# Neighbourhood attention read column by column, a tail with split half-precision products, and a copy and two reduces moved in global attention

**Profile.** How to read it: one execution, slowest core, us unless ns; L and a number is a source line. 1 busy time by engine, 2 the same in 40 slices (tenths; PEclk the granted TensorE clock), 3 DMA queues, 4 the chain that set the end, 5 groups by cost and what they waited for, 6 DMA issues and landing times. The chain is left out here.

```text
span 5641.5 us, 143623 instructions
## 1 busy us (share of the span) xinstructions
PE 4714.4 (84%) x48485; PEld 3114.0 (55%) x48485; DVE 3655.5 (65%) x7064; ACT 3772.6 (67%) x5790; POOL 2394.1 (42%) x3014
## 2 busy tenths in 40 slices
PE   6567887998684565787995879999999999999997
PEld 4355665776351343565673536665666666666665
DVE  5567883121211555786443678888888888888883
ACT  5467884442120674787672549998999899989993
POOL 4322222221000342333332736666666666666664
PEclk9788998999677777898996979999999999999999
DMA  4445443111536334554224740101010101010105
GB/s 138 142 105 117 104 87 84 48 55 56 143 64 177 121 119 107 126 118 111 75 74 123 239 102 0 39 0 39 0 39 0 39 0 39 0 39 0 38 0 190
DMA packets 561343, 436.80 MB, mean 77 GB/s; under 512 B 225947, under 2 KB 541469, under 8 KB 548893
## 3 DMA queue, kind: packets, MB, share of 16 engines
q1 hardware_dynamic: 561053, 432.94, 29.8%
HBM read 273.11 MB, written 159.74 MB: 77 GB/s over the span
## 5 line engine op out<-in xcount | busy, mean ns | idle before, releaser
L594 POOL TENSOR_TENSOR ga_p_lo<-ga_p,ga_p_hi 128x512 f16<-128x512 f32 x1281 | 1461.4, 1158 | 804.8 <-DVE ga_p_lo L755 728.1
L736 DVE TENSOR_REDUCE ga_part_max<-ga_mx 128x1 f32<-128x512 f32 x2096 | 1378.0, 686 | 170.5 <-PE ga_mx L610 158.5
L705 ACT ACTIVATE ga_p<-ga_st 128x1024 f32<-128x1024 f32 x1027 | 1051.7, 1024 | 243.5 <-PE ga_st L628 183.6
L708 ACT ACTIVATE ga_p_hi<-ga_st 128x1024 f16<-128x1024 f32 x1026 | 1044.9, 1018 | 0.8 <-issue 0.8
L610 PE MATMUL ga_mx<-ga_k_hh,ga_q_hl 128*128 128x512 f16 x2096 | 808.2, 386 | 72.8 <-DVE ga_part_max L736 44.6
L648 PE MATMUL ga_o_ps<-ga_v,ga_p_hi 128*128 128x64 f16 x8192 | 861.4, 195 | 1.3 <-issue 1.3
L646 PE MATMUL ga_o_ps<-ga_v,ga_p_hi 128*128 128x65 f16 x8192 | 859.1, 193 | 0.0
L650 PE MATMUL ga_o_ps<-ga_v,ga_p_lo 128*128 128x65 f16 x8192 | 856.8, 192 | 0.0
L646 PEld LDWEIGHTS ga_o_ps<-ga_v,ga_p_hi 128*128 128x128 f16 x8192 | 761.3, 96 | 95.0 <-issue 12.3
L626 PE MATMUL ga_st<-ga_q_hl,ga_k_hh 128*128 (+1 forms) x2054 | 781.6, 381 | 12.1 <-issue 11.0
L648 PEld LDWEIGHTS ga_o_ps<-ga_v,ga_p_hi 128*128 128x128 f16 x8192 | 760.4, 97 | 55.5 <-issue 2.9
(11 more groups left out here) (194 smaller groups left out, 8363.9 us busy)
## 6 DMA issues: line engine op xcount, KB each, us to landing
l_q<-qk_local SPq DMA_DIRECT2D x136, 256.0 KB, 5.4
l_k<-qk_local SPq DMA_DIRECT2D x136, 256.0 KB, 7.6
qk_local<-f_qks SPq DMA_DIRECT2D x128, 256.0 KB, 2.8
v_local<-f_vs SPq DMA_DIRECT2D x32, 520.0 KB, 3.2
att_local<-l_o SPq DMA_DIRECT2D x32, 512.0 KB, 5.2
t_a<-att_local SPq DMA_DIRECT2D x32, 512.0 KB
x<-t_y SPq DMA_DIRECT2D x128, 128.0 KB
f_x<-x SPq DMA_DIRECT2D x32, 512.0 KB, 4.1
```

Source lines behind the costliest of these rows:

```text
L594: pool.tensor_tensor(p_lo[kp % RING][:, h, :], p32[kp % RING][:, h, :], p_hi[kp % RING][:, h, :], ALU.subtract).then_inc(low_pool, 1)
L705: act.activation(p32[kp % RING][:, :, :], st[kp % ST][:, :, :], ACT.Exp, scale=exp_scale)
L708: act.activation(p_hi[kp % RING][:, :, :], st[kp % ST][:, :, :], ACT.Exp, scale=exp_scale).then_inc(exp_done, 1)
L736: dve.tensor_reduce(part_max[:, k // KC, part:part + 1], mx[x][:, :], AX.X, ALU.max).then_inc(mx_read, 1)
```

**Starting point.**

| what | value |
|---|---|
| time, median of 3 | 5636.32 us (5630.84 to 5640.19) |
| the profiled execution, time | 5643.39 us |
| the profiled execution, span | 5641.5 us |
| busy: PE / DVE / ACT / POOL | 84% / 65% / 67% / 42% of the span |
| mean granted TensorE clock | 0.907 of full speed |

**Computes.**

```python
# block 0: 8 heads of 32 channels, 7x7 neighbourhoods
q, k, v = qkv(layernorm(x)); q = q * hd ** -0.5
k_nb, v_nb = k[:, :, ih, iw], v[:, :, ih, iw]          # each pixel's k*k neighbours
attn = softmax(einsum('bnijd,bnijkd->bnijk', q, k_nb))
x = x + proj(einsum('bnijk,bnijkd->bnijd', attn, v_nb))
x = x + fc2(gelu(fc1(layernorm(x))))                    # 256 -> 1024 -> 256
# block 1: 2-D Fourier transform, two block-diagonal complex layers, inverse transform, + x
# block 2: as block 0, with arsinh in place of layernorm, 3x3 neighbourhoods, 256 -> 512 -> 256
# block 3: group norm, then 4 heads of 64 channels, every pixel with all 4096 of its image
atten = softmax(einsum('bihd,bjhd->bijh', q, k) * scale)
out = einsum('bijh,bjhd->bihd', atten, v) @ w_out + xn
```

**Patch.** In local attention a chunk keeps its rows of the window, but its keys are numbered column by column. So the score product of a unit becomes one product for each chunk (the key operand now steps a whole image row from element to element), the host lays the masks out to match, and each value load has columns outermost in its source. The order of loads changes too: one quarter of a value group is issued after each head, where two halves were issued after two of four heads; at the start the loads wait for less.

The tail of block 0 is a new function. Its projection and second MLP product take three float16 products (high x high, high x low, low x high) in place of one float32 product; VectorE and GpSimd make the low parts, and the projection is issued later within a group.

In global attention the copy of the maxima into `q_hm` goes from VectorE to ScalarE, and VectorE does both reduces of a step ahead of the low part instead of one on each side of it.

```diff
 # global attention
-    COL_STEP, ROW_STEP, COPY_STEP = 7, 8, 9
+    COL_STEP, ROW_STEP, COPY_STEP = 7, 8, 12
 ...
+            def rows_to_q(mj, u, q0):                      # on ScalarE
+                act.wait_ge(rows_ready, mj + 1)
+                act.activation(q_hm[u][hd:P, bass.ds(q0, GT)], row_ps[hd:P, :], ACT.Copy).then_inc(q_ready, 1)
+            def attend(j, u_next, q_next):
+                for kp in range(LEAD, KP + LEAD):
+                    high(kp)
+                    if kp == COPY_STEP:
+                        rows_to_q(j + 1, u_next, q_next)
+                    whole(j * KP, kp + 1)
 ...
-            def rows_to_q(mj, u, q0):                      # on VectorE
-                dve.wait_ge(rows_ready, mj + 1)
-                dve.tensor_copy(q_hm[u][hd:P, bass.ds(q0, GT)], row_ps[hd:P, :]).then_inc(q_ready, 1)
 ...
-                    reduce_half((j + n) * UNITS, k, 0)
+                    for x in range(2):
+                        reduce_half((j + n) * UNITS, k, x)
                     if kp + 1 < KP:
                         low(j, kp + 1)
                     else:
                         low(j + 1, 0)
-                    reduce_half((j + n) * UNITS, k, 1)
 ...
 # local attention: loads
                         sp.dma_start(vwin[x][0:n * wc, t * NC + ch, :],
-                                     img[a:a + n, c0:c0 + wc, :]).then_inc(v_loaded[x][t * PARTS // PATCHES], 16)
+                                     img[a:a + n, c0:c0 + wc, :].rearrange("r c f -> c r f")).then_inc(
+                                         v_loaded[x][t * PARTS // PATCHES], 16)
+            def load_part(n):
+                group, part = (n + 1) // HG + 1, (n + 1) % HG
+                if group < B * NHG:
+                    load_v(group // NHG, group % NHG, [part])
+            sp.dma_start(idt[:, :], ident).then_inc(consts_in, 16)
             load_head(0, 0)
-            sp.dma_start(idt[:, :], ident).then_inc(consts_in, 16)
             sp.dma_start(mask[:, :, :], masks.rearrange("v p n -> p v n").bitcast(BF16)).then_inc(consts_in, 16)
-            sp.wait_ge(consts, CONSTS)
-            load_v(0, 0)
+            sp.wait_ge(v_zeroed, NHG)
+            for part in range(2):
+                load_v(0, 0, [part])
             load_head(1, 1)
+            for part in range(2, PARTS):
+                load_v(0, 0, [part])
+            load_part(-1)
             for n in range(B * heads):
 ...
                     load_head(n + 2, u)
-                for half in range(2):
-                    last = n - half
-                    parts = range(half * PARTS // 2, (half + 1) * PARTS // 2)
-                    if last == 0:
-                        for x in range(1, NHG):
-                            load_v(0, x, parts)
-                    elif last > 0 and (last + 1) % HG == 0 and last + 1 + heads - HG < B * heads:
-                        load_v(last // heads + 1, last % heads // HG, parts)
+                load_part(n)
 # local attention: scores
-                pe.matmul(dst, q4[u][:, t * P:(t + 1) * P], k4[u][:, kr:kr + wr, kc:kc + wc],
-                          start=True, stop=False)
-                pe.matmul(dst, idb[:, :], mask[:, 3 * vr + vc, :], start=False, stop=True).then_inc(sc_ready, 1)
+                for ch in range(NC):
+                    a, n_rows = kr + cr * ch, rows_of(ch)
+                    pe.matmul(dst[:, ck * ch:ck * ch + n_rows * wc], q4[u][:, t * P:(t + 1) * P],
+                              k4[u][:, a:a + n_rows, kc:kc + wc].rearrange("p r c -> p c r"),
+                              start=(ch == 0), stop=False, skip_group_check=True)
+                pe.matmul(dst, idb[:, :], mask[:, 3 * vr + vc, :], start=False, stop=True,
+                          skip_group_check=True).then_inc(sc_ready, 1)
 ...
 # tail of block 0: split_tail_phase, called in place of tail_phase
+    PROJECT_AT = 1 if kind == "arsinh" else 3
 ...
+            def project(i, u):                             # TensorE
 ...
+                        for n, (ap, wpart, c) in enumerate((*parts, c) for parts in (HH, HL, LH) for c in range(CH)):
+                            if (half, t, n) == (0, 0, 2 * CH):
+                                pe.wait_ge(at_lo, CH * (g + 1))
+                            last = pe.matmul(pp[half][:, t * C:(t + 1) * C],
+                                             (aT_hi, aT_lo)[ap][:, c, tt * P:(tt + 1) * P],
+                                             (wp_hi, wp_lo)[wpart][:, c, :], start=(n == 0), stop=(n == 3 * CH - 1))
 ...
+            def second(g, half):                           # TensorE
+                for c in range(FT):
+                    if half == 0:
+                        pe.wait_ge(h_split, FT * g + c + 1)
+                    for t in range(2):
+                        tt = 2 * half + t
+                        for n, (hp, wpart) in enumerate((HH, HL, LH)):
+                            last = pe.matmul(op[half][:, t * C:(t + 1) * C],
+                                             (hT_hi, hT_lo)[hp][:, c, tt * P:(tt + 1) * P],
+                                             (w2_hi, w2_lo)[wpart][:, c, :], start=(c == 0 and n == 0 and t == 0),
+                                             stop=(c == FT - 1 and n == 2), skip_group_check=True)
 ...
+            def split_hidden(g, m):                        # VectorE
+                dve.wait_ge(h_ready, FT * g + m + 1)
+                dve.tensor_scalar(hT_hi[:, m, :], hT[:, m, :], OPERAND_SCALE, None, ALU.mult).then_inc(h_hi, 1)
+                dve.wait_ge(h_hi, FT * g + m + 1)
+                dve.scalar_tensor_tensor(hT_lo[:, m, :], hT[:, m, :], OPERAND_SCALE, hT_hi[:, m, :],
+                                         ALU.mult, ALU.subtract).then_inc(h_split, 1)
 ...
-    tail_phase(nc, "t0", "layer", att_l, x0, ident, a["w_proj0"], a["b_proj0"], x1, True,
+    split_tail_phase(nc, "t0", "layer", att_l, x0, ident, a["w_proj0"], a["b_proj0"], x1, True,
```

More of the change, by code:

```diff
@@ L709, in high @@
                                scale=exp_scale).then_inc(exp_done, 1)
[L711 to L715, removed]
+            def rows_to_q(mj, u, q0):
+                act.wait_ge(rows_ready, mj + 1)
+                act.activation(q_hm[u][hd:P, bass.ds(q0, GT)], row_ps[hd:P, :], ACT.Copy).then_inc(q_ready, 1)
+            def attend(j, u_next, q_next):
                 for kp in range(LEAD, KP + LEAD):
                     high(kp)
+                    if kp == COPY_STEP:
+                        rows_to_q(j + 1, u_next, q_next)
                     whole(j * KP, kp + 1)
@@ L723, in _ @@
                                ACT.Copy).then_inc(sums_out, 1)
+            rows_to_q(0, 0, 0)
+            for kp in range(LEAD):
+                whole(0, kp)
+                high(kp)
+            whole(0, LEAD)
+            with act.Fori(0, HEADS // 2) as a:
+                for u in range(2):
+                    with act.Fori(0, QB - 1) as qb:
+                        attend(a * (2 * QB) + u * QB + qb, u, (qb + 1) * GT)
+                    attend(a * (2 * QB) + u * QB + QB - 1, 1 - u, 0)
         @block.vector
@@ L756, in low, with attend @@
                                       ALU.subtract).then_inc(low_dve, 1)
-            def attend(a, j, u, qb, u_next, q_next):
+            def attend(a, j, u, qb):
                 steps = Chain(dve, dve_steps, 2 + OWN * j)
@@ L766, in attend @@
                         low(j + 1, 0)
-                    reduce_half((j + n) * UNITS, k, 1)
-                    if kp == COPY_STEP:
-                        rows_to_q(j + 1, u_next, q_next)
                     if kp == COL_STEP:
@@ L793, in _ @@
             max_to_cols(0, Chain(dve, dve_steps, 0))
-            rows_to_q(0, 0, 0)
             for k in range(EARLY):
@@ L801, in _ @@
                     with dve.Fori(0, QB - 1) as qb:
-                        attend(a, a * (2 * QB) + u * QB + qb, u, qb, u, (qb + 1) * GT)
-                    attend(a, a * (2 * QB) + u * QB + QB - 1, u, QB - 1, 1 - u, 0)
+                        attend(a, a * (2 * QB) + u * QB + qb, u, qb)
+                    attend(a, a * (2 * QB) + u * QB + QB - 1, u, QB - 1)
 PATCHES = (H // PR) * (W // PC)
@@ L829, in neighbour_masks @@
 def neighbour_masks(k):
-    wr, wc, _, _ = window(k)
+    wr, wc, rows, chunks = window(k)
     out = np.full((3, 3, PR, PC, wr, wc), MASKED, np.float32)
@@ L842, in neighbour_masks @@
                     out[vr, vc, r, c, a:a + k, b:b + k] = 0.0
-    return (out.reshape(9, P, wr * wc).view(np.uint32) >> 16).astype(np.uint16)
+    out = out.reshape(9, P, wr, wc)
+    out = np.concatenate([out[:, :, rows * ch:rows * (ch + 1)].transpose(0, 1, 3, 2).reshape(9, P, -1)
+                          for ch in range(chunks)], -1)
+    return (np.ascontiguousarray(out).view(np.uint32) >> 16).astype(np.uint16)
 def local_attention_phase(nc, name, qk, v, ident, masks, out, heads, k, scale):
@@ L862, in local_attention_phase @@
     PARTS = 4
+    assert PARTS == HG
     TWO = 2
```

(5 more changed lines are left out.)

369 lines of the change are left out of this document (added).

**Estimate beforehand.** PE was taken to bound the tail and lead global attention, with DVE, PE and ACT level in local attention. Terms 60 + 100 - 30 + 10 made 140 us less: 5497 us, range 5420 to 5590 us.

**Effect.** New time over old: 1.0148, so slower.

The changed kernel takes 5711.31 us (median; 5710.78 to 5726.04) against 5633.58 us before: 1.0148 times the time before, 95% interval 1.0122 to 1.0174. It is slower by about 78 us; about 136 us less was forecast. The profiled execution has a span of 5724.2 us, 82.7 us over the 5641.5 us of before.

The account below looks back on a forecast made before the run.

Parts of the forecast that it names:

- TensorE idles under 3 us of 141, so at most 10 us are gained: Global attention: PE leads, busy 138.08 of 141 us and idle under 3 us, so at most 10 us gained.
- 30 us of loss for more score products and the stride: Local attention: one or two more score products per unit and strided keys, over 1024 units, lose 30 us.
- the strongest rival: Local attention: strided keys make PE set the pace, 0.3 us more per unit, 307 us, about 5770 us total; held unlikely.
- 100 us of the 146 us of waits for loads go: Local attention: spread loads and columns outermost remove most of PE's 146 us of waits for keys and values; 100 us counted.
- The tail: 60 us less: Tail of block 0: float16 products save about 68 us, less some 8 us for splitting weights at the start.
- The price of the products: Tail: a float32 product takes 0.43 us, three float16 products of 256 columns about 0.32 us.
- the splits fit on VectorE: Tail: the new splits on DVE fit, since it is busy only 28.41 of 141 us.
- the 4.3 us that were expected: Tail: saving per group from cheaper products, forecast as about 68 us over 16 groups of 40 products.

**Why the prediction was wrong.**

The main cause of the measured outcome is two losses, of which the forecast put one at nothing and the other at 30 us. Both reduces of a step ahead of VectorE's low part (its share of the low halves of the probabilities) cost 75 us in global attention (with this order alone the kernel before took 5708.58 us instead of 5633.27 us), and keys read with a stride cost 108 us in local attention (with the keys read in order, and all else as in the change, the two phases took 606.2 and 460.1 us instead of 705.3 and 469.2 us). Against them stand gains of 73 us from the rest of the change in local attention, the loads above all, and 30 us from the tail. The forecast's sum, 60 + 100 - 30 + 10 = 140 us less, became 30 + 73 - 108 - 75: 80 us more.

**Global attention: TensorE idles under 3 us of 141, so at most 10 us are gained.** This step failed, in kind and not in size. TensorE was busy 138.08 of 141 us, but its busy time includes the latency of pipelined matmuls, and a loop can be bound by other engines while TensorE looks full. Here the pace is set by VectorE and GpSimd, which make the low parts in turns, each part waiting for the other engine's last one. A row of the page before showed it (count | busy us, mean ns | idle us before, and what ended it):

```profile
L594 POOL TENSOR_TENSOR ga_p_lo<-ga_p,ga_p_hi 128x512 f16<-128x512 f32 x1281 | 1461.4, 1158 | 804.8 <-DVE ga_p_lo L755 728.1
```

GpSimd stood 804.8 us ahead of its low parts, 728.1 us of it until VectorE's low part came; with the 1461.4 us of its own work that fills the phase. The prediction doesn't speak of this wait. What VectorE does between two of its low parts lengthens this chain as soon as it outlasts GpSimd's own part of 1.16 us: with a pair of reduces (1.28 us) GpSimd stood 0.80 to 0.81 us, with a pair of reduces and small operations longer. Such operations come twice in a block of queries: three small ones that turn the maxima into columns, and the division of the output. In the changed order they come right behind the low part, while GpSimd works, and the tensor_scalar on 4 elements takes 1.14 us instead of 0.41 us. GpSimd's two long stops in a block grew from 1.55 to 2.15 us; 2 x 0.6 us x 64 blocks = 77 us, and the stage became 74.8 us longer. That the longer small operation as such isn't the cause was shown by a kernel that gave it its old length, by putting one reduce behind the low part again in two of 16 steps: it had as much work between two low parts and was as slow, 5703.26 us. That the place of the work counts was shown by taking the kernel with the new order alone and moving the three operations on the maxima ahead of the low part, where VectorE waits for GpSimd in any case: 5654.46 us instead of 5708.58 us.

**The copy to ScalarE.** The 10 us would have had to come from it or from the order. With the copy of the maxima moved to ScalarE alone, the kernel before took 5630.16 us against 5633.27 us, within the uncertainty: neither a gain nor a part of the loss.

**Local attention: 30 us of loss for more score products and the stride, as TensorE is not alone in setting the pace.** The mechanism had been named, as the strongest rival, and mis-sized: the stride cost 108 us over 1024 units, 99.1 us of it in the 512 units of block 0, and the additional products nothing that shows. Three products of 110, 110 and 88 columns held TensorE 0.51 us with a step of 128 bytes between neighbouring columns, and 0.13 to 0.15 us with the columns of an image row side by side. A unit of block 0 took 1.16 us instead of 0.96 us, and TensorE, busy 133.97 of 144 us, set the pace there; VectorE was busy only 111.70 us. In block 2, with 180 columns a unit, the reason given held better: the stride cost 9.1 us. The rival's own price, 0.3 us in every unit and 307 us in all, was too high by almost three times, since the product's extra 0.38 us in block 0 became only 0.20 us more in a unit: part of it fell into time that TensorE had left. The Trainium skill (SBUF — State Buffer, "Specifications (TRN2)") states that a line of 16 bytes needs at least two hits for full bandwidth, and that going to a new line pays a penalty. The trace agrees, and gives the price here: nearly four times the time.

**Local attention: 100 us of the 146 us of waits for loads go.** Right in direction, and too high by about a third: with the keys read in order the two phases were 32.7 and 39.9 us shorter than before, 73 us. TensorE's waits for keys, 89.4 us, are gone; a quarter of a value group now goes out after each head, so that no head's keys queue behind half a group any more. The waits for values stayed (57.6 us; 56.2 before); they all fall into the first head of a phase, before the spreading can help. Nothing shows that columns outermost made the value loads faster: SyncE took 40.32 us to issue 48 of them at the start, 0.84 us each, where it had taken 71.45 us for 96, 0.74 us each. No run separates the order of the loads from their layout, or from TensorE's clock, which rose along with the fewer stops (granted between 440 and 850 us: 0.91 before, 0.96 with the keys in order).

**The tail: 60 us less.** It got 30.0 us shorter. The price of the products was right: 16 float32 products took 6.91 us (1139.84 to 1146.75 us of the kernel before), the 48 float16 products in their place 5.24 us (1149.47 to 1154.71 us after), 0.43 against 0.33 us. What failed is the step that the splits fit on VectorE because it was busy only 28.41 of 141 us. In the new tail TensorE waits for the low parts of the hidden layer and for the normalised input, which the same VectorE has to make one after the other. These are waits of PE and of PEld in the kernel after, 1002 to 1380 us (total us, times, longest us); before, PE and PEld had none such between 987 and 1350 us:

```profile
PE t_tp L1700 <- DVE t_xn L1910: 9.4, 14, 0.7
PE t_op L1728 <- DVE t_hT_lo L1867: 8.7, 38, 0.2
```

```profile
PEld t_op L1728 <- DVE t_hT_lo L1867: 21.4, 46, 0.5
PEld t_tp L1700 <- DVE t_xn L1910: 13.3, 14, 1.0
```

The weight loads alone stand 34.7 us in 378 us, 2.5 us for each group of tokens. A group took 27.5 us (13 groups from 1011.21 to 1368.88 us, by the first product on the normalised input), and 29.4 us before (12 groups from 999.87 to 1352.38 us; the forecast had 29.2). Less the 4.3 us that were expected, plus 2.5 us, makes 27.6, and 16 groups that are 1.9 us shorter make the 30 us. In nearly every group some of VectorE's splits are held up beside GpSimd's additions of the residual. VectorE's and GpSimd's timelines in one group:

```profile
1216.58 2.73 DVE L1867 SCALAR_TENSOR_TENSOR t_hT_lo<-t_hT,t_hT_hi 128x512 f16<-128x512 f32 x1
...
1222.39 1.94 DVE L1865 TENSOR_SCALAR t_hT_hi<-t_hT 128x512 f16<-128x512 f32 x1
1224.37 0.69 DVE L1867 SCALAR_TENSOR_TENSOR t_hT_lo<-t_hT,t_hT_hi 128x512 f16<-128x512 f32 x1
1224.97 0.42 DVE L1865 TENSOR_SCALAR t_hT_hi<-t_hT 128x512 f16<-128x512 f32 x1
```

```profile
1216.22 2.54 POOL L1658 TENSOR_TENSOR t_res<-t_y,t_b 128x1024 f32<-128x1024 f32 x1
1221.69 2.35 POOL L1658 TENSOR_TENSOR t_res<-t_x,t_bp 128x1024 f32<-128x1024 f32 x1 [2.94 <-DMA t_x<-in_x]
```

Of the 128 low parts 111 took 0.69 us and 17 took 2.72 or 2.73 us, about one in each group. TensorE's waits follow, at the low parts that VectorE makes next. How much of the missing 30 us comes from these stops, no run here separates; the account of the tail is read from the traces alone.

**What to carry to other kernels.**

Ask of a loop which chain of waits closes on itself before taking the engine with the highest busy share for the limit: two engines that work in turns can set the pace (here GpSimd, 67% busy, and VectorE, 88% busy, beside a TensorE of 98%), and then it counts what either does between two turns. Lay an operand of TensorE so that neighbouring columns are neighbours in memory, or price the stride from the trace of one product before building on it. A change of several parts in phases that don't overlap is read by phase: cut the span at the barriers first, and the gains and losses that a total hides lie open.

**What the runs showed of the hardware.**

- A float16 operand streamed with 128 bytes from column to column took TensorE 0.51 us for 308 columns, against 0.13 to 0.15 us side by side.
- Splitting a product of 308 columns into three with the same weights cost TensorE nothing that the timeline shows.
- A VectorE tensor_scalar on 128x4 elements took 0.18, 0.41 or 1.14 us, by how much of a GpSimd operation of 1.16 us was still to come when it started; reduces that read PSUM kept their 0.69 us beside the same operation.
- A VectorE split on 128x512 elements took 2.73 us instead of 0.69 us when a GpSimd addition of 2.54 us had started 0.36 us earlier.
